# Attention by chunks of 512 queries over all heads, with the other stages as jobs between its steps

**Profile.** The page is one execution under the profiler, slowest core; times in us unless marked ns, Lnnn a source line. Parts: engine busy times, 40 slices in busy tenths (PEclk is TensorE's granted clock), DMA queues, the critical chain, the costliest instruction groups (busy, mean ns, idle before and its releaser), DMA issues.

```text
span 1517.0 us, 23741 instructions; the slowest of 8 cores (1497.8 to 1517.0 us)
## 1 busy us (share of the span) xinstructions
PE 1373.9 (91%) x8001; PEld 719.2 (47%) x8080; DVE 585.9 (39%) x974; ACT 539.6 (36%) x799; POOL 389.1 (26%) x540
## 2 busy tenths in 40 slices
PE   3297999999999789689989899999999999999996
PEld 2143333333333234334547548657567576576463
DVE  6455365666533369313222223232232232232222
ACT  0264677878788746310211111202202111111010
POOL 2254121222221236640212121230221121211221
PEclk9998999999999999789999999999999999999998
DMA  8998234343232479798878967977978978789683
GB/s 266 247 142 113 72 91 129 109 128 98 56 60 55 96 200 313 171 153 187 152 147 185 145 163 170 166 165 164 177 175 168 184 171 144 175 172 150 147 290 100
DMA packets 67426, 235.08 MB, mean 155 GB/s; under 512 B 12000, under 2 KB 12016, under 8 KB 66928
## 3 DMA queue, kind: packets, MB, share of 16 engines
q0 software_dynamic: 43088, 155.25, 55.0%
q1 hardware_dynamic: 19616, 65.73, 13.1%
q10 hardware_dynamic: 4608, 12.58, 2.5%
HBM read 327.88 MB, written 46.19 MB: 247 GB/s over the span
## 4 chain that ended last, share of the span: by engine, by line
PE 75%; DMA 12%; ACT 4%; issue 3%; DVE 2%; POOL 1%; another core or an unknown queue 1%; SPq 0%; ACTq 0%; DVEq 0%; POOLq 0%
PE S L698 35%; PE z L745 9%; PE ut L745 8%; PE ut L506 7%; PE S L565 6%; PE z L589 5%; PE z L594 3%; DMA wf<-wmod 3%; DMA xt<-x 3%; ACT PT L884 3%; DMA xw<-x 2%; PE S L524 2%; DMA y<-XR,il_s 1%; DMA ring<-wrt 1%
## 5 line engine op out<-in xcount | busy, mean ns | idle before, releaser
L698 PE MATMUL S<-XgT,ring 128*128 128x384 bf16 x2048 | 337.6, 328 | 6.5 <-DVE act L1225 4.2
L930 ACT ACTIVATE sil<-S 128x384 f32<-128x384 f32 (+2 forms) x240 | 109.3, 455 | 635.5 <-PE S L698 618.5
L1225 DVE TENSOR_TENSOR act<-sil,S 128x384 bf16<-128x384 f32 (+2 forms) x240 | 122.2, 510 | 425.5 <-PE S L698 409.0
L698 PEld LDWEIGHTS S<-XgT,ring 128*128 128x128 bf16 x2048 | 201.3, 98 | 141.1 <-issue 10.8
L698 PE MATMUL S<-Hb,shw 128*128 128x256 bf16 (+1 forms) x1792 | 230.0, 291 | 7.3 <-DVE act L1225 7.2
L884 ACT ACTIVATE PT<-S 128x1024 bf16<-128x1024 f32 x224 | 212.9, 1030 | 42.0 <-PE S L565 41.5
L698 PEld LDWEIGHTS S<-Hb,shw 128*128 128x128 bf16 x1792 | 175.9, 98 | 61.2 <-issue 15.7
L315 POOL DMA_DIRECT2D ring<-wrt x168 | 89.8, 537 | 395.8 <-PE S L698 341.3
L1340 POOL TENSOR_SCALAR_AFFINE_SELECT PT<-PT 128x256 bf16<-128x256 bf16 x128 | 69.6, 552 | 253.7 <-ACT PT L884 202.4
L565 PE MATMUL S<-Qb,Kb 64*128 64x512 bf16 (+3 forms) x640 | 115.7, 355 | 14.2 <-ACT PT L884 11.5
L506 PE MATMUL ut<-Hb,wqk 128*128 128x512 bf16 x489 | 116.6, 379 | 2.3 <-DMA wqk<-wqk 0.9
(11 more groups left out here) (111 smaller groups left out, 1298.8 us busy)
## 6 DMA issues: line engine op xcount, KB each, us to landing
ring<-wrt POOLq DMA_DIRECT2D x168, 512.0 KB, 12.3
wm<-wmod SPq DMA_DIRECT2D x32, 512.0 KB, 4.6
wbf<-wrt POOLq DMA_DIRECT2D x24, 512.0 KB, 10.0
shw<-wsh POOLq DMA_DIRECT2D x24, 512.0 KB, 12.6
ring<-wbf POOLq DMA_DIRECT2D x24, 512.0 KB, 6.1
wf<-wmod SPq DMA_DIRECT2D x16, 512.0 KB, 12.2
xt<-x ACTq DMA_DIRECT2D x16, 512.0 KB, 26.0
xw<-x SPq DMA_DIRECT2D x16, 512.0 KB, 6.0
```

Of the source, the lines that this page charges most:

```text
L698: mm = e.matmul(out, w[:, m * 1024 + dc * 128: m * 1024 + (dc + 1) * 128], rhs, start=(dc == 0), stop=(dc == DC - 1), skip_group_check=True)
L930: e.activation(sil[q % 2][:, 0:n], S2[q % 2][:, 0:n], AF.Silu).then_inc(a_sl, 1)
L1225: e.tensor_mul(act[:, a0 + ic * n:a0 + (ic + 1) * n], sil[q % 2][:, 0:n], S2[q % 2][:, 512:512 + n]).then_inc(v_act, 1)
```

**Old kernel.**

| what | us |
|---|---|
| time, median of 3 runs (lowest to highest) | 1526.79 (1520.95 to 1590.61) |
| span of the profiled execution, slowest core (all cores) | 1517.0 (1497.8 to 1517.0) |
| TensorE busy | 1373.9 (91%) |
| VectorE / ScalarE / GpSimd busy | 585.9 / 539.6 / 389.1 |
| bytes moved by the core's DMA queues | 235.08 MB, mean 155 GB/s |

**Computes.**

```python
mod = (_silu(L0_c) @ L0_wmod).reshape(L0_c.shape[0], 6, 1, -1)
sa, ca, ga, sb, cb, gb = (mod[:, 0], mod[:, 1], mod[:, 2], mod[:, 3], mod[:, 4], mod[:, 5])
...
h = _layernorm(x, axis=-1) * (1 + ca) + sa
x = x + ga * _L0_attn_ref(h, L0_attn_W_K, L0_attn_W_Q, L0_attn_W_V, L0_attn_W_O)
h = _layernorm(x, axis=-1) * (1 + cb) + sb
x = x + gb * _L0_ffn_ref(h, ...)
# attention: causal softmax(q k^T / 8) v over 16 heads, then W_O
# ffn: every token through a shared SwiGLU (1024 -> 2048 -> 1024) and through the
# one of 8 routed SwiGLU experts that has its largest gate logit
```

**Modification.** The steps of the attention are put in another order: chunk of 512 queries outside, head pair inside. All K and V of the tokens so far stay in SBUF (`pairs`), and Q and the turned input exist for one chunk at a time. Everything else ahead of the experts becomes a job of about eight matmuls (`T` turns the input, `K`, `Q`, `V` project, `O` is half a tile of the output projection, `H` turns the second norm's output, `L` gate logits) and is put between the steps by a table. Jobs share two halves of one PSUM tensor. The values of a step are two steps behind its scores (`LAG`), with 6 instead of 4 buffers for the exponentials. Q and K weights are fetched again for each chunk, in three buffers instead of two. The first norm's modulation is applied when the turned tile is copied out of PSUM, and no longer by rows spread over the partitions with matmuls. Norms move from ScalarE and GpSimd to VectorE. The first seven gate and up units of the shared expert stand between the last output projections and the router. GpSimd copies the last expert's weights to bf16 within chunks 1 to 3 instead of mostly ahead of the attention.

```diff
-FILL = (3, 7, 11, 17, 23, 29, 35, 39)
-STEPS = [(fc, qc, pc) for fc in range(FC) for qc in range(NTC)
+STEPS = [(qc, fc, pc) for qc in range(NTC) for fc in range(FC)
          for pc in range(4 * qc + 4)]
...
+FRONT = turns(0) + qk(0, (0, 1)) + vs(0, range(4))
+BY_GROUP = {
+    (0, 0): qk(0, (2, 3)) + vs(0, range(4, 8)) + qk(0, (4,)),
+    (0, 1): qk(0, (5, 6, 7)) + turns(1),
+    (0, 2): vs(1, (0, 1, 2)) + qk(1, (0,)),
...
+    (0, 6): qk(1, (4,)),
+    (0, 7): qk(1, (5,)),
+    (1, 0): qk(1, (6, 7)) + turns(2),
...
+    (3, 0): qk(3, (7,)) + outs((0,)),
+    (3, 1): outs((1, 2)) + outs((3,))[:1],
...
+    (3, 7): [("H", 9), ("H", 10), ("H", 11), ("L", 2)],
+}
+LAST = outs((12, 13, 14, 15)) + [("H", t) for t in range(12, 16)] + [("L", 3)]
...
+    pairs = at("pairs", [128, FC * BW], BF16, 0)
+    zs = at("zs", [128, 3 * FC * CH], BF16, 80)
+    Qb = at("Qb", [128, FC * CH], BF16, 104)
+    hT = at("hT", [128, DC * CH], BF16, 112)
...
+                def bank_free(job):
+
+                    n = FPOS[job]
+                    if n >= 2:
+                        wait_kept(e, FJOBS[n - 2])
...
                 def values(i):
-                    fc, qc, pc = STEPS[i]
-                    g = fc * NTC + qc
...
+                    qc, fc, pc = STEPS[i]
+                    g = qc * FC + fc
                     e.wait_ge(a_exp, i + 1)
                     if pc >= 4 * qc:
                         e.wait_ge(g_sel, diag_of(i) + 1)
                     if pc == 0:
                         if g == 0:
-                            e.wait_ge(a_T, NB)
                             e.wait_ge(g_one, 1)
                         else:
                             e.wait_ge(v_za, g)
...
+                            e.wait_ge(v_zb, g)
+                        if fc % 4 == 0:
+                            wait_kept(e, ("V", 4 * qc + 3, fc // 4))
...
-                for i in range(NST + 1):
-                    if i + 2 < NST:
-                        scores(i + 2)
-                    if i:
-                        values(i - 1)
-                        if (i - 1) % NPAIR in FILL and nu < 8 * FC:
-                            unit(nu)
-                            nu += 1
...
+                for job in FRONT:
+                    job_of(job)
+                scores(0)
+                scores(1)
+                for i in range(NST + LAG):
+                    v = i - LAG
+                    if i + 2 < NST:
+                        scores(i + 2)
+                    if v >= 0:
+                        values(v)
+                        for job in AFTER.get(v, ()):
+                            job_of(job)
+
+                gate_up("s", 0, 0)
+                gate_up("s", 0, 1)
+                for t in range(12, NB):
+                    project_o(t, 0)
+                    project_o(t, 1)
+                for k in range(4):
+                    turn_h2(12 + k)
+                    gate_up("s", 0, 2 + k)
+                logits(3)
+                gate_up("s", 0, 6)
...
-                def load_qk(fc):
-                    e.dma_start(wqk[fc % 2][:], wqk_h.ap()[fc]
-                                ).then_inc(ld_qk[fc % 2], 16)
...
+                def load_qk(n):
+                    if n >= NWQ:
+                        m = n - NWQ
+                        wait_done(e, ("Q", m // FC, m % FC))
+                    e.dma_start(wqk[n % NWQ][:], wqk_h.ap()[n % FC]
+                                ).then_inc(ld_qk[n % NWQ], 16)
```

More of the change, by code:

```diff
@@ L39, with first_step, last_step, qk @@
 NRING = 8
-NXT = 7
-NSHA = 8
-CAST0 = (E8 - 1) * NUN
-CAST_AT = [(fc, p) for fc in range(FC - 3, FC) for p in (6, 18, 30)]
-assert NB - 1 + len(CAST_AT) == NUN
+NXT = 3
+NWQ = 3
+def first_step(qc, fc):
+    return STEPS.index((qc, fc, 0))
+def last_step(g):
+    return first_step(g // FC, g % FC) + 4 * (g // FC) + 3
+def qk(c, fcs):
+    return [(kind, c, fc) for fc in fcs for kind in "KQ"]
+def vs(c, ks):
+    return [("V", 4 * c + k % 4, k // 4) for k in ks]
+def turns(c):
+    return [("T", c, m) for m in range(4)]
@@ new lines, in by_act, with kept @@
+def by_act(job):
+    return job[0] == "V" or (job[0] == "T" and job[2] % 2 == 0)
+def kept(n):
+    return sum(1 for j in FJOBS[:n + 1] if by_act(j) == by_act(FJOBS[n]))
+MOD_AT, STAT_AT, NORM_AT, WO_AT = {}, {}, {}, {}
+for _n in range(16, 26):
+    _k = _n - 16
+    MOD_AT[first_step(0, 2) + (_k * 22) // 10] = _n
+for _n in range(26, 40):
+    MOD_AT[first_step(1, (_n - 26) // 2) + 2 + 4 * (_n % 2)] = _n
+for _n in range(40, 48):
+    MOD_AT[first_step(2, _n - 40) + 2] = _n
+for _t, _v in ((7, first_step(0, 0) + 2), (8, first_step(0, 3)),
+               (9, first_step(0, 4)), (10, first_step(0, 5)),
+               (11, first_step(0, 6)), (12, first_step(1, 2)),
+               (13, first_step(1, 3)), (14, first_step(1, 4)),
+               (15, first_step(1, 5))):
+    STAT_AT[_v + 1] = _t
@@ new lines @@
+for _t, _v in ((4, first_step(0, 0)), (5, first_step(0, 0) + 1),
+               (6, first_step(0, 0) + 3), (7, first_step(0, 1) + 1),
+               (8, first_step(0, 4) + 2), (9, first_step(0, 5) + 2),
+               (10, first_step(0, 6) + 2), (11, first_step(0, 7) + 2),
+               (12, first_step(1, 3)), (13, first_step(1, 4)),
+               (14, first_step(1, 5)), (15, first_step(1, 6))):
+    NORM_AT[_v] = _t
+for _n in range(8):
+    WO_AT[first_step(2, 4 + _n // 2) + 4 + 4 * (_n % 2)] = _n
@@ new lines @@
+STAT2_AT = {STEP_OF["O", t, 1] + 1: t for t in range(12)}
+ROW_AT = {v + 1: t for v, t in STAT2_AT.items()}
+SPREAD_AT = {v + 5: t for v, t in STAT_AT.items()}
+SPREAD_AT.update({v + 5: NB + t for v, t in STAT2_AT.items()})
+OVER_AT = {last_step(g) + 6: g for g in range(NG - 1)}
+SCALE_AT = {last_step(g) + (4 if g < FC else 5): g for g in range(NG - 1)}
+PLUS_AT = {v + 5: t for v, t in STAT2_AT.items()}
+QK_AT = {}
+for _n in range(2, FC * NTC - NWQ):
+    _v = min(STEP_OF["Q", _n // FC, _n % FC] + 5,
+             STEP_OF["K", (_n + NWQ) // FC, (_n + NWQ) % FC] + 2)
+    QK_AT.setdefault(_v, []).append(_n + NWQ)
@@ new lines @@
+CAST0 = (E8 - 1) * NUN
+CAST_AT = {first_step(q, f) + 4 * q - 1: 8 * (q - 1) + f
+           for q in range(1, NTC) for f in range(FC)}
+assert len(CAST_AT) == NUN
+SH_AT = {STEP_OF["O", 3, 1] + 6: (0, 1), STEP_OF["O", 7, 1] + 6: (2, 3),
+         STEP_OF["O", 11, 1] + 6: (4, 5), first_step(3, 6) + 6: (6, 7, 8),
+         first_step(3, 6) + 10: (9, 10), first_step(3, 7) + 6: (11, 12)}
+assert len(MOD_AT) == 32 and len(STAT_AT) == 9 and len(NORM_AT) == 12
+assert len(WO_AT) == 8 and len(SPREAD_AT) == 21 and len(OVER_AT) == NG - 1
@@ L52, in diag_of @@
+assert len(SCALE_AT) == NG - 1 and len(PLUS_AT) == 12 and len(SH_AT) == 6
 def diag_of(i):
-    return sum(1 for (_f, qc, pc) in STEPS[:i] if pc >= 4 * qc)
+    return sum(1 for (qc, _f, pc) in STEPS[:i] if pc >= 4 * qc)
 SLICES = [(0, 4)] + [(4 + 2 * s, 2) for s in range(6)]
@@ L146, in build_nc @@
[L146 to L155, removed]
@@ L195, in build_nc, with at @@
[L195 to L201, removed]
+    RC = BASE + 200 * KB
+    def at(name, shape, dtype, kb):
+        return nc.alloc_sbuf_tensor_at(name, shape, dtype,
+                                       offset=BASE + int(kb * KB))
@@ new lines, in build_nc @@
+    stB = [at(f"stB{i}", [128, 512], F32, 160 + 2 * i) for i in range(2)]
+    rec = [at(f"rec{i}", [128, 512], F32, 164 + 2 * i) for i in range(2)]
+    xt = [at(f"xt{i}", [128, D], F32, 168 + 4 * i) for i in range(NXT)]
+    hb = [at(f"hb{i}", [128, D], BF16, 184 + 2 * i) for i in range(TPC)]
+    wf = [at(f"wf{i}", [128, D], F32, 4 * i) for i in range(8)]
+    wm = [at(f"wm{i}", [128, D], F32, o) for i, o in enumerate((96, 100, 192))]
+    c_bc = at("c_bc", [128, D], F32, 196)
+    ga_bc = at("ga_bc", [128, D], F32, 168)
@@ new lines, in build_nc @@
+    wos = [at(f"wos{i}", [128, D], F32, 172 + 4 * i) for i in range(2)]
+    xw = [at(f"xw{i}", [128, D], F32, 168 + 4 * i) for i in range(4)]
+    xn = [at(f"xn{i}", [128, D], F32, 184 + 4 * i) for i in range(2)]
+    h2tm = [at(f"h2tm{i}", [128, D], BF16, 192 + 2 * i) for i in range(NH2)]
+    sb_bc = at("sb_bc", [128, D], F32, 120)
+    cb_bc = at("cb_bc", [128, D], F32, 124)
+    Hc = [at(f"Hc{i}", [128, DC * CH], BF16, o)
+          for i, o in enumerate((0, 12, 20, 32))]
+    XgT = at("XgT", [128, DC * CAP], BF16, 0)
@@ L202, in build_nc @@
+    ring = [at(f"ring{i}", [128, UNIT], BF16, o) for i, o in enumerate(
+        (104, 108, 112, 116, 120, 124, 184, 188))]
+    act = at("act", [128, 20 * 512], BF16, 144)
+    gx_bc = at("gx_bc", [128, D], F32, 164)
+    shw_at = ([80 + 4 * i for i in range(6)] + [40 + 4 * i for i in range(10)]
+              + [128 + 4 * i for i in range(4)]
+              + [168 + 4 * i for i in range(4)])
     shw = [at(f"shw{i}", [128, UNIT], BF16, o) for i, o in enumerate(shw_at)]
@@ L251, in build_nc @@
         ld_wm = [sem(f"ld_wm{i}") for i in range(3)]
+        ld_wo = [sem(f"ld_wo{i}") for i in range(2)]
```

(226 more changed lines are left out.)

956 lines of the change are left out of this document (411 added, 545 removed).

**After the run.** Change in run time: +2.9%.

The change makes the kernel slower: 1567.14 us (median of 5 runs) against 1524.71 us, a ratio of 1.0287 (95% interval 1.0263 to 1.0311), or 42 us.

The account below looks back on a forecast made before the run. TensorE was taken to set the end nearly throughout, the change removing the pieces with their losses and next to no matrix work. Terms -11 - 72 + 89 - 60 + 12 = -42 us gave 1482 us, range 1448 to 1518.

Parts of the forecast that it names:

- The start: Ahead of the attention: 13 us of first norms shrink by 11, 92 us of norms, projections and first units by 72.
- The attention: Attention: 56 moved jobs add 107 us, less some 18 of 23 us idle filled: +89, making 462 us.
- ScalarE's room: In the attention: ScalarE's exponentials, 212.9 + 54.4 us, stay well below its 462 us.
- The weights: First chunk: Q and K weights fetched four times, beside value weights, x and wmod, cost an estimated 12 us of waits.
- The strongest counter-argument: Attention: weight loads and VectorE's fixed order stall each of 32 groups 2 to 3 us: about 1560 us; slower, chance 0.14.
- The end: Output projection and second norm, 82 us: 15 us of output jobs and some 7 of latency stay, -60.

**Why the prediction was wrong.**

The forecast was 1482 us, about 42 us faster; the kernel took 1567.14, 42 us slower. The mechanism that was missed, and the main cause of the outcome, is that the attention became a place where TensorE waits for ScalarE and VectorE. It takes 538.5 us, where 371.4 were measured before and the forecast comes to about 472. On one core TensorE's waits for exponentials rose from 13.0 to 32.2 us, and those for the copies that free the accumulator of the values from 1.5 to 16.0 us. Leaving out two pieces of work that stand ahead of TensorE's next input, the reciprocal of the softmax sums on ScalarE and most of the side work on VectorE, brought it to 489.7 us and the kernel to 1521.65 us, the time before the change. Of the 85 us between forecast and result, 66 lie in the attention and 18 at the start.

**The start.** The forecast let the stretch ahead of the attention fall by 83 us (11 and 72). It fell by 65, from 162.9 to 97.9, so this term was 18 us too large. VectorE's program has the norm statistics of three later x tiles between the last modulation rows and waited there three times, 7.6, 9.5 and 6.2 us on one core, for loads that the first chunk did not need yet; then the addition of one on the modulation row took 6.96 us beside GpSimd's fill of the value columns. With both moved, the first score matmul stood at 77.8 us, a fall of 85.

**The attention.** This step failed. Moved matrix jobs of 107 us were to enter it, to take up some 18 us of the 23 us that TensorE idled there, and 12 us of waits for weights were to come on top: 89 + 12 = 101 us more. It grew by 167. On one core TensorE's busy time rose by 123 us (353.0 to 476.5), and its idle time rose from 18.0 to 61.5 us, where 17 were expected. Some 15 us of the busy time go with the lower clock: with the two pieces left out the same matmuls took 461.7 us, at a mean granted clock of 0.98 and not 0.96. That is 109 us more than before and close to the 107, partly by luck, as the forecast had no term for the transposes and gate logits that moved in too (their lines are busy for 17 us, some of it under other matmuls). Fillers did not close the gaps. A gap filler helps where TensorE waits for one step's exponential; it doesn't where ScalarE holds the next exponential back behind 1.9 us of other work and both buffers for scores are full, or where the one accumulator of the values is not yet copied out. In its most laden groups VectorE had modulation rows, statistics and norms ahead of that copy.

**ScalarE's room.** The forecast compared the sum of exponentials, 267 us, with an attention of 462 us and found room. ScalarE was indeed busy for only 357 of 538 us. But the room was in the wrong places: the order within a group, not the sum, set the waits. With all the work kept, the reciprocal's three instructions put behind three different exponentials and VectorE's use of it three steps later, the attention took 521.2 us instead of 538.5, and the ratio to the kernel before fell from 1.0287 to 1.0122.

**The weights.** The waits for transfers that were priced at 12 us were about that size: without the added weight loads and the copies of the last expert's weights, the attention was 9 us shorter. But the wait is another one than meant. TensorE waited only 2.8 us directly for Q and K weights on one core; most of the 9 us is one wait of 4.3 to 10.0 us, depending on the core, for a copy that stands in VectorE's program behind a modulation row still on its way. It is gone on all cores without the added transfers. The strongest counter-argument, a fixed order in which every engine waits for every other, was right in kind, and its price, 1560 us, close to the measured time. The closeness is partly luck: it named weight loads and VectorE and not ScalarE's reciprocal, which cost most, and it priced 2 to 3 us in each of 32 groups, 64 to 96 us, where idle time rose by 44 us and the lower clock and the start made up the rest. It was given too small a chance.

**The end.** A gain of 60 us was expected after the attention and 62 was measured (974.7 to 912.2 us from the last value matmul to the end, on cores 4 to 7). That step held.

What stays open: the kernel before had the reciprocal in ScalarE's order too, as two instructions, 1.3 us a group, and the change made three of them, 1.9 us; no run separates that third instruction from the fuller schedule around it. And with both pieces left out, TensorE still idles for 35 us of 497 on one core, more than the 18 us before. The trace puts 14 of these down to two waits, 6.3 and 8.1 us, behind VectorE while it waits 6.3 and 13.1 us for modulation rows to land. No run moves these loads, so what that would give is not shown.

**What to carry to other kernels.**

Merging stages so that the busiest engine always has something to do also merges the programs of the engines that feed it. Where these run in one fixed order, ask for each buffer that the busiest engine needs next what stands ahead of its release in the other engines' programs, and how much slack the buffers give in us; a sum of busy time well below the span says nothing about that. Follow a wait one engine further than the one it is put down to: some of what looked like VectorE's work was VectorE waiting for a load. Work without a deadline goes behind the release, in short pieces, never in one row longer than the buffers last; and no load that is needed later should be waited for ahead of one that is needed now.

**What the runs showed of the hardware.**

An addition over 128x8 elements on VectorE took 6.96 us. In the kernel after, core 5, GpSimd's fill runs in the same time:
```profile
70.40 0.08 DVE L1124 DVE_READ_ACCUMULATOR wf<-wf,c_bc 128x1 f32 x1
70.59 6.96 DVE L1131 TENSOR_SCALAR modc<-modc 128x8 f32<-128x8 f32 x1
```
```profile
70.60 6.92 POOL L1522 MEMSET pairs<- 128x8192 bf16 x1 [36.87 <-DVE wf L1124]
```
In the kernel whose fill waits for this addition, core 5, it takes 0.17 us, and the copies out of PSUM that now run beside the fill keep their usual 0.99 us for two:
```profile
56.28 0.17 DVE L1134 TENSOR_SCALAR modc<-modc 128x8 f32<-128x8 f32 x1
...
56.56 0.99 DVE L1198 TENSOR_SCALAR hT<-ut,modc 128x512 bf16<-128x512 bf16 x2
56.58 6.92 POOL L1526 MEMSET pairs<- 128x8192 bf16 x1 [23.52 <-DVE modc L1134]
```
The Trainium skill, "SBUF — State Buffer", section "SBUF: two separate sides", says that VectorE and GpSimd share a pair of ports under an exclusive lock: where a VectorE instruction in a two-port mode meets one of GpSimd, the one that starts second waits for the whole instruction of the first. The trace agrees in kind: 6.96 us beside a fill of 6.92 us, 0.17 us without it. That this addition runs in such a mode no run here shows, and the two start within 0.01 us of each other.

Stalls cost TensorE twice. After a wait of 2.01 us the granted clock of the next 5.1 us was 0.67, and so it was after six of the eight waits for an exponential of more than 1.5 us on one core. Over the attention it was 0.96 with 61.5 us of idle time, and 0.98 with 35.3, when the reciprocal and most of VectorE's side work were left out.
